# Retention in the retention and mixture-of-experts kernel: queries by feature, keys and values in one product, variances packed by head and chunk

## The edit

Queries: the query product is turned round, so that its result has the features on the partitions and the tokens along the row, and a second product with the weight's columns swapped in pairs gives each feature's partner. The rotation of the queries is then two products with a table in one instruction, and the queries are no longer transposed. Keys and values come from one product of 256 columns per tile. The variances are written by four small products into 64 columns, packed as head (32 rows) by chunk; the square root and the reciprocal work on 64 columns instead of 256; a multiplication with a chunk mask and a product spread the result back over 256 columns. Scores come first in the slot of TensorE, masking is split in two halves round the reciprocal on VectorE, the states go before the rotation, and on ScalarE the copy of the values goes before that of the output.

```diff
     pos = np.arange(SEQ, dtype=f32)
     nang = (pos[:, None] * angle[None, :]).astype(f32).astype(np.float64)
     cos, sin = np.cos(nang), np.sin(nang)
-    ct = np.zeros((P, QPS, 2, 2, DM)); st = np.zeros_like(ct)
+    kc = np.zeros((P, QPS, 2, DM)); ks = np.zeros_like(kc)
+    qcs = np.zeros((DM, QPS, 2, 2, P))
+    sign = np.where(dim % 2 == 0, -1.0, 1.0)
     for q in range(QPS):
         for a in range(2):
             ps = (2 * q + a) * P + part
             rel = (ps % CH) - CH // 2
-            for qk, sgn in ((0, 1.0), (1, -1.0)):
-                dec = gam[hf][None, :] ** (sgn * rel[:, None])
-                ct[:, q, a, qk] = cos[ps][:, dim // 2] * dec
-                st[:, q, a, qk] = sin[ps][:, dim // 2] * dec * np.where(dim % 2 == 0, -1.0, 1.0)
-    c["cos"], c["sin"] = ct.reshape(P, -1), st.reshape(P, -1)
+            up, down = (gam[hf][None, :] ** (s * rel[:, None]) for s in (1.0, -1.0))
+            kc[:, q, a] = cos[ps][:, dim // 2] * down
+            ks[:, q, a] = sin[ps][:, dim // 2] * down * sign
+            qcs[:, q, 0, a] = (cos[ps][:, dim // 2] * up).T
+            qcs[:, q, 1, a] = (sin[ps][:, dim // 2] * up * sign).T
...
     cdec = gam[hf] ** float(CH)
     c["cdecs"] = np.repeat(np.stack([0 * cdec, cdec, cdec, cdec, cdec], 1)[:, None], 32, 1).reshape(P, -1)
     c["kept"] = np.where((feat % 32 // DH)[:, None] == (np.arange(32) // DH)[None, :], cdec[:, None], 0.0)
     c["hmask"] = (feat % 32 // DH)[:, None] == np.arange(4)[None, :]
     c["causal"] = np.arange(CH)[None, :] >= (part % CH)[:, None]
-    c["heads"] = np.where(hf[:, None] == hf[None, :], 1.0 / DH, 0.0)
+    c["heads"] = np.where(hf[:, None] == np.arange(32)[None, :], 1.0 / DH, 0.0)
+    c["spread"] = (part % 32)[:, None] == hf[None, :]
...
     c["elt"] = np.broadcast_to((np.arange(NE)[None, :] < np.arange(NE)[:, None]).reshape(1, -1), (P, NE * NE))
     c["dest"] = TOPK * (part[:, None] * NT + np.arange(NT)[None, :]) - TOPK * TOK
     c["gidx"] = np.broadcast_to(np.concatenate([np.arange(NFULL), np.arange(NHALF)]), (P, NET))
-    late = ("cos", "sin", "cdecs", "kept", "hmask", "causal", "heads")
+    late = ("cos", "sin", "turns", "cdecs", "kept", "hmask", "causal", "heads", "spread", "chunk")
     c = {n: c[n] for n in sorted(c, key=lambda n: n in late)}
     at, off = {}, 0
     for n, a in c.items():
...
         wrow = sb("wrow", [P, 4, DM])
-        wqk = sb("wqk", [P, 2, DM])
-        wvc = sb("wvc", [P, DM])
+        wqq = sb("wqq", [P, 2, DM])
+        wkv = sb("wkv", [P, 2, DM])
         gwr = sb("gwr", [NE, DM])
         gwT = sb("gwT", [P, P])
         gbb = sb("gbb", [P, NE])
...
                 eng.wait_ge(sem("turned"), m + 1)
                 if due(m - 1):
                     eng.wait_ge(sem("retained"), m - 1)
-                eng.activation(qk[:, par].rearrange("p k t -> p (k t)"), BB[:], ACT.Copy).then_inc(sem("qk_kept"), 1)
+                eng.activation(qk[:, par, 1], BB[:, 0:2 * P], ACT.Copy).then_inc(sem("k_kept"), 1)
+                eng.activation(qk[:, par, 0], qkf[:, 0:2 * P], ACT.Copy).then_inc(sem("q_kept"), 1)
             def q_by_head(m, par):
-                eng.wait_ge(sem("turned"), m + 1)
+                eng.wait_ge(sem("rotated"), m + 1)
                 for hh in range(4):
-                    ins = eng.activation(qz[:, par, hh], BB[:, 0:2 * P], ACT.Identity, scale=T("hmask")[:, hh:hh + 1])
+                    ins = eng.activation(qz[:, par, hh], qkf[:, 0:2 * P], ACT.Identity, scale=T("hmask")[:, hh:hh + 1])
                 ins.then_inc(sem("qz_kept"), 1)
             def v_out(m, par):
-                eng.wait_ge(sem("v_projected"), m + 1)
+                eng.wait_ge(sem("kv_projected"), m + 1)
                 if due(m - 1):
                     eng.wait_ge(sem("deltas"), m - 1)
                     eng.wait_ge(sem("v_spread"), m - 1)
-                eng.activation(vpl[:, par].rearrange("p a d -> p (a d)"), BB[:, 0:256], ACT.Copy).then_inc(sem("v_kept"), 1)
+                eng.activation(vpl[:, par], BB[:].rearrange("p (a k d) -> p a k d", a=2, k=2)[:, :, 1], ACT.Copy).then_inc(sem("v_kept"), 1)
             def spread_v(k, par):
@@ -541,8 +547,8 @@
                 eng.wait_ge(sem("variances"), n + 1)
                 if due(n):
-                    eng.wait_ge(sem("gn_rstd"), n)
-                eng.activation(stdv[:], BST[:, 0:2 * P], ACT.Sqrt, bias=T("eps")).then_inc(sem("gn_std"), 1)
+                    eng.wait_ge(sem("gn_inverse"), n)
+                eng.activation(stdv[:], BST[:, 0:CH], ACT.Sqrt, bias=T("eps")).then_inc(sem("gn_std"), 1)
             def s_out(n):
@@ -579,12 +585,12 @@
                 if back:
                     square(n + 1)
                     r_out(n + 1, (q + 1) % 2)
-                if last:
-                    s_out(n)
                 if front:
                     v_out(n + 4, q % 2)
                     if rolled or n + 6 < NPAIR:
                         eng.dma_start(xin[:, q % 2], s_all[:, ds((n + 6) * 2, 2), :].rearrange("p a d -> p (a d)")).then_inc(sem(f"xn_T_in{q % 2}"), 16)
+                if last:
+                    s_out(n)
             eng.wait_ge(sem("tables"), 16)
             std(0)
@@ -714,19 +720,23 @@
                 eng.wait_ge(sem("weights"), 96)
                 eng.wait_ge(sem("weights_turned"), 4)
-                for w in range(2):
-                    eng.tensor_copy(wqk[:, w], BK[4 + w][:, 0:DM])
+                eng.tensor_copy(wqq[:, 0], BK[4][:, 0:DM])
+                for z in range(2):
+                    eng.tensor_copy(wqq[:, 1].rearrange("p (n two) -> p n two", two=2)[:, :, z],
+                                    BK[4][:, 0:DM].rearrange("p (n two) -> p n two", two=2)[:, :, 1 - z])
+                eng.tensor_copy(wkv[:, 0], BK[5][:, 0:DM])
                 step(eng.tensor_reduce(vmean[:], BK[6][:, 0:DM].rearrange("p (h u) -> p h u", u=DH), AX.X, ALU.add))
                 step(eng.tensor_scalar(vmean[:], vmean[:], 1.0 / DH, None, ALU.mult))
-                step(eng.tensor_tensor(wvc[:].rearrange("p (h u) -> p h u", u=DH), BK[6][:, 0:DM].rearrange("p (h u) -> p h u", u=DH),
+                step(eng.tensor_tensor(wkv[:, 1].rearrange("p (h u) -> p h u", u=DH), BK[6][:, 0:DM].rearrange("p (h u) -> p h u", u=DH),
                                        vmean[:].rearrange("p (h o) -> p h o", o=1).broadcast_to([P, NH, DH]), ALU.subtract))
                 eng.tensor_copy(bwo[:], BK[7][:, DM:2 * DM])
                 eng.tensor_scalar(wog[:], wrow[:, 3], gcol[:, 0:1], None, ALU.mult).then_inc(sem("projections"), 1)
             causal = T("causal").rearrange("p (o t) -> p o t", o=1).broadcast_to([P, 8, CH])
             kept = T("kept").rearrange("p (o v) -> p o v", o=1).broadcast_to([P, 4, 32])
-            cosT = T("cos").rearrange("p (q w) -> p q w", q=QPS)
-            sinT = T("sin").rearrange("p (q n two) -> p q n two", q=QPS, two=2)
+            cosT = T("cos").rearrange("p (q a w) -> p q a w", q=QPS, a=2)
+            sinT = T("sin").rearrange("p (q a n two) -> p q a n two", q=QPS, a=2, two=2)
+            turnsT = T("turns").rearrange("p (q k w) -> p q k w", q=QPS, k=2)
             def delta_out(m, q):
@@ -750,36 +760,45 @@
             def rotate(m, q):
-                eng.wait_ge(sem("qk_projected"), m + 1)
-                eng.tensor_tensor(t1[:], BA[:], cosT[:, q], ALU.mult).then_inc(sem("position_parts"), 1)
-                src = BA[:].rearrange("p (n two) -> p n two", two=2)
-                dst2 = t2[:].rearrange("p (n two) -> p n two", two=2)
+                eng.wait_ge(sem("q_projected"), m + 1)
+                eng.tensor_tensor(t12[:, :, 0:2 * P], BA[:].rearrange("p (k w) -> p k w", k=2), turnsT[:, q], ALU.mult).then_inc(sem("position_parts"), 1)
+                eng.wait_ge(sem("v_kept"), m + 1)
+                k = BB[:].rearrange("p (a k d) -> p a k d", a=2, k=2)[:, :, 0]
+                eng.tensor_tensor(t12[:, 0, 2 * P:].rearrange("p (a d) -> p a d", a=2), k, cosT[:, q], ALU.mult).then_inc(sem("position_parts"), 1)
+                src = k.rearrange("p a (n two) -> p a n two", two=2)
+                to = t12[:, 1, 2 * P:].rearrange("p (a n two) -> p a n two", a=2, two=2)
                 for z in range(2):
-                    eng.tensor_tensor(dst2[:, :, z], src[:, :, 1 - z], sinT[:, q, :, z], ALU.mult).then_inc(sem("position_parts"), 1)
-                eng.wait_ge(sem("position_parts"), 3 * (m + 1))
-                eng.tensor_tensor(qf[:].rearrange("p a k w -> p (a k w)"), t1[:], t2[:], ALU.add).then_inc(sem("rotated"), 1)
+                    eng.tensor_tensor(to[:, :, :, z], src[:, :, :, 1 - z], sinT[:, q, :, :, z], ALU.mult).then_inc(sem("position_parts"), 1)
+                eng.wait_ge(sem("position_parts"), 4 * (m + 1))
+                if due(m):
+                    eng.wait_ge(sem("qz_kept"), m)
+                    eng.wait_ge(sem("q_kept"), m)
+                eng.tensor_tensor(qkf[:], t12[:, 0], t12[:, 1], ALU.add).then_inc(sem("rotated"), 1)
```

(102 more changed lines are left out.)

## The computation

```python
Q = einsum('bsd,hud->bshu', x, WQ); K = ...WK; V = ...WV
Q = xpos_rotate(Q); K = xpos_rotate(K)     # pairs: (x0*cos - x1*sin, x0*sin + x1*cos)
QK = einsum('bihd,bjhd->bhij', Q, K)
scale = 1.0 - 2.0 ** (-5.0 - arange(h))
QKD = QK * decay_mask(s, scale)[None]      # scale**(i-j) where i >= j, else 0
R = einsum('bhij,bjhd->bihd', QKD, V)
R = group_norm(R, gamma, beta, h)          # (R - mean) * rsqrt(var + 1e-5) per token and head
y = R @ WO
...
x = x + s * g
```

## Where the time went without the edit

| what | value |
|---|---|
| median of three runs | 616.56 us |
| the profiled execution | 618.95 us, span 617.1 us |
| busy: TensorE (PE) | 513.4 us, 83% of the span |
| busy: VectorE (DVE) | 427.2 us, 69% |
| busy: ScalarE (ACT) | 338.1 us, 55% |
| busy: GpSimd (POOL) | 332.9 us, 54% |
| chain that ended last | PE 50%, DVE 27%, issue 11%, DMA 6% |
| retention's instructions on the chain | masking of the scores (L783) 9%, reciprocal of the deviation (L767) 4%, rotation (L758 and L754) 5% |

### Its profile

One profiled execution on the slowest core, in us unless ns is written; L12 is line 12 of the kernel. 1 busy time (PEld: TensorE's weight loads), 2 busy tenths in 40 slices (PEclk: granted clock), 3 DMA queues, 4 the chain that ended last, 5 costly groups with the idle time before them and its releaser, 6 DMA issues.

```text
span 617.1 us, 23955 instructions
## 1 busy us (share of the span) xinstructions
PE 513.4 (83%) x8787; PEld 449.4 (73%) x8787; DVE 427.2 (69%) x1217; ACT 338.1 (55%) x932; POOL 332.9 (54%) x372
## 2 busy tenths in 40 slices
PE   4867998799999999988899999999999998885000
PEld 3755766577777777766799999999999998784000
DVE  6958789699999999999444444444444457553676
ACT  5753766467777777766455444445554455454221
POOL 7730078777777777750146666566666556433000
PEclk9995899889999999999899999999999999998555
DMA  8860003932222222223167777777777768883996
GB/s 237 266 89 18 12 20 119 248 114 79 70 71 70 70 81 72 71 78 135 59 226 254 252 250 244 246 257 257 255 250 255 249 228 288 291 293 120 309 291 210
DMA packets 85563, 108.02 MB, mean 175 GB/s; under 512 B 13430, under 2 KB 67969, under 8 KB 85392
## 3 DMA queue, kind: packets, MB, share of 16 engines
q1 hardware_dynamic: 72784, 86.41, 44.5%
q0 software_dynamic: 8416, 17.13, 8.5%
q10 hardware_dynamic: 4320, 3.93, 2.0%
HBM read 33.61 MB, written 23.32 MB: 92 GB/s over the span
## 4 chain that ended last, share of the span: by engine, by line
PE 50%; DVE 27%; issue 11%; DMA 6%; SPq 3%; ACT 2%; DVEq 1%; POOL 0%; ACTq 0%; POOLq 0%
PE bank L1174 19%; PE bank L1183 18%; DVE xall L783 9%; DMA work<-y_d 4%; DVE rstd L767 4%; DVE t L758 3%; DVE t L754 2%; PE bank L1164 2%; DVE sg L748 2%; PE bank L1043 1%; PE bank L995 1%; DVE bst L693 1%; PE bank L977 1%; PE bank L1059 1%; SPq L297 1%
## 5 line engine op out<-in xcount | busy, mean ns | idle before, releaser
L467 POOL DMA_INDIRECT y_d<-work,yi x135 | 131.8, 976 | 142.9 <-DVE work L906 112.5
L445 POOL DMA_INDIRECT xs_d<-work,posu x128 | 124.8, 975 | 39.4 <-issue 38.7
L1174 PE MATMUL bank<-work 128*128 128x256 f32 (+1 forms) x632 | 133.6, 355 | 8.1 <-issue 7.1
L1183 PE MATMUL bank<-work 128*128 128x128 f32 x1080 | 133.6, 275 | 0.4 <-DVE work L900 0.4
L1183 PEld LDWEIGHTS bank<-work 128*128 128x128 f32 x1080 | 126.8, 192 | 0.6 <-DVE work L900 0.6
L1174 PEld LDWEIGHTS bank<-work 128*128 128x128 f32 x632 | 104.7, 192 | 19.7 <-issue 8.9
L900 DVE TENSOR_TENSOR work<-bank,work 128x256 f32<-128x256 f32 (+1 forms) x79 | 30.5, 386 | 123.9 <-PE bank L1183 122.4
L640 ACT ACTIVATE work<-bank,work 128x256 f32<-128x256 f32 (+1 forms) x316 | 113.9, 450 | 0.1
L633 ACT ACTIVATE work<-bank 128x256 f32<-128x256 f32 (+1 forms) x79 | 27.8, 353 | 128.7 <-PE bank L1164 128.7
L783 DVE TENSOR_TENSOR xall<-bank,tab 128x512 f32<-128x512 f32 x128 | 78.9, 674 | 0.0
L517 ACT ACTIVATE qz<-bank,tab 128x256 f32<-128x256 f32 x128 | 50.2, 475 | 27.9 <-PE bank L1030 27.9
(11 more groups left out here) (149 smaller groups left out, 774.4 us busy)
## 6 DMA issues: line engine op xcount, KB each, us to landing
work<-stagef SPq DMA_DIRECT2D x79, 578.0 KB, 3.6
work<-y_d SPq DMA_DIRECT2D x16, 512.0 KB, 5.3
work<-xs_d SPq DMA_DIRECT2D x56, 133.0 KB, 3.0
xall<-in_x SPq DMA_DIRECT2D x17, 256.0 KB, 4.0
out<-work SPq DMA_DIRECT2D x16, 256.0 KB, 3.3
xin<-s_all ACTq DMA_DIRECT2D x30, 128.0 KB
xall<-in_x SPq DMA_DIRECT2D x12, 320.0 KB, 4.1
tab<-tables SPq DMA_DIRECT2D x1, 2242.0 KB, 11.1
```

The lines of the kernel that those rows point to most:

```text
L445: eng.indirect_dma_start(xs_d, bass.IndirectOffsetOnAxis(ap=posu[:, t, k:k + 1], axis=0), xn[:, t, :], None).then_inc(sem(f"rows_sent{j % ...
L467: eng.indirect_dma_start(y_d, bass.IndirectOffsetOnAxis(ap=yi[:, b, s:s + 1], axis=0), yb[:, b, s, :], None, bounds_check=TOPK * TOK - 1, ...
L1174: mm(BS[c][:, par * ET:par * ET + rows], wb[:, b, c * P:(c + 1) * P], xT[:, par, 0:rows], start=True, stop=True).then_inc(sem("layer1"), 1)
L1183: ins = mm(bank[:, s * DM:(s + 1) * DM], hT[:, par, c, s * P:(s + 1) * P], wb[:, b, W1W + c * DM:W1W + (c + 1) * DM], start=(c == 0), stop ...
```

## On the chip

The edit cost 2.8% of the run time.

| kernel | median, us | runs | ratio to the kernel before, 95% interval |
|---|---|---|---|
| before | 616.57 | 4 | |
| after | 634.15 (632.35 to 635.53) | 4 | 1.0284 [1.0249, 1.0318] |

The change makes the kernel slower by 17.6 us, 2.8%. The profiled execution of after has a span of 630.4 us beside 617.1 us before, so the traces account for 13.3 us of it.

What follows compares the result with a forecast made beforehand. The prediction took a new ring of waits of 7.2 us per slot, against 7.01 us before, to bound retention's slots. It summed 616.6 + 4.8 (22 slots) - 2 (first slots) = 619.4 us, range 612 to 626 us.

Steps and rivals of the forecast that it cites:

- VectorE sets the pace before, and will no longer.: Retention's steady slots: VectorE, busy 96.72 of 100 us, sets the 7.01 us slot; after the change it needs about 6.3 us.
- Its slot was forecast at 6.3 us: VectorE's steady slot: reciprocal from 1.73 to an estimated 0.5 us, chunk-mask multiplication adding some 0.4 us, about 6.3 us in all.
- The rotation stays about as long.: VectorE's rotation in each retention slot was taken to last about as long as before the change.
- TensorE gains 0.1 to 0.2 us per slot, and its own work is 6.85 us.: TensorE's slot: 0.1 to 0.2 us more work; slots at its own 6.85 us were the faster case, 611 us, chance 0.28.
- A ring through the copy of the values, the keys' rotation, two masks, the small reciprocal, the spreading product and the next projections makes 7.2 us.: Retention's steady slots: a new ring of waits closes once per slot, summing to 7.2 us, 0.2 more than the old slot.
- The spreading product, priced at 0.5: TensorE's product spreading the reciprocals, counted as 0.5 us of the 7.2 us ring of waits.
- 22 slots, 0.2 us each, 4.8 us together.: Rolled loops: over about 22 retention slots, the ring's 0.2 us excess per slot costs about 4.8 us.
- Minus 2 us for the first slots, because VectorE is lighter.: First slots, where VectorE also does the routing: a lighter VectorE slot helps, 2 us taken off.
- the sum: Whole kernel: 616.6 us before, plus 4.8 us over 22 slots, minus 2 us for the first slots, giving 619.4 us.

## Looking back

### Why the prediction was right in direction and far too small in size

The main cause. The kernel lost 17.6 us because the new projections (queries by feature, keys and values in one product) close a ring of waits round the engines that is longer than any engine's own work in a slot, and because the new orders delay the first slots. With the projections an undisturbed slot lasts 7.42 us, while TensorE's own work in it is 6.92 us and VectorE is busy 6.53 us; before, a slot lasted 7.01 us, and VectorE was busy 6.98 us of it.

The shares, by four kernels that all have the new orders. The new projections cost 0.5 us per slot, whatever the group norm: with the old group norm the 17 slots go from 7.04 to 7.53 us, with the packed one from 7.10 to 7.60 us. In whole runs that is 11.3 us (622.9 to 634.15) and 8.5 us (625.7 to 634.15) of the 17.6 us lost. The new orders of the slot, put alone into the kernel before, cost 6.3 us (616.6 to 622.9). The packed variances, the part that relieves VectorE, bring nothing: 2.8 us more without the new projections, which the intervals hardly tell from none (1.006 to 1.012 against 1.011 to 1.023), and no difference with them.

Why the projections cost, with the packed group norm: the undisturbed slot grows from 6.79 to 7.42 us, and only 0.13 of these 0.63 us are work of TensorE. The wide product of keys and values takes 0.86 us from start to start where the values alone took 0.48, and two transposes fewer give back 0.22. The other 0.50 us are waits on TensorE: 0.39 ahead of the state deltas for the keys' rotation, which stands behind the merged product and behind the copy of the values that shares its result's bank, and 0.11 ahead of the spreading product for VectorE's reciprocals.

That waits set the slot, and not TensorE's work, is seen where a link of the ring is taken out. Letting VectorE rotate the keys ahead of the copy of the values, with TensorE's work unchanged, brought the undisturbed slot from 7.42 to 7.13 us; the first wait went, the second grew to 0.20 us. Leaving out the spreading product, another link, brought all 17 slots to 6.73 us, with 6.29 us of work on TensorE, and the kernel to 619.5 us. But the keys' rotation ahead of the copy won nothing in the whole kernel (634.05 us): the first slots came 4.6 us later, and beside the indirect stores its slots were still 7.48 us.

With the old group norm the undisturbed slot grows only from 7.00 to 7.22 us, with VectorE busy in 7.11 us of it; the rest of its 7.53 us came in slots beside the stores, where the scores took up to 1.73 us from start to start instead of 1.13.

The wait of one reader for the other can't be dropped as the kernel stands: keys and values lie in one PSUM bank, so that an order of the two readers or a second bank is needed (a second bank was not tried). The Trainium skill, page "PSUM — Partial Sum Buffer", section "PSUM bank collisions raise a hardware error", says that two engines may not access one bank and quadrant at the same time, two readers included, and that the hardware does not arbitrate. No run here shows such a collision; all kernels here order the two readers.

Point by point:

- *VectorE sets the pace before, and will no longer.* Right: 96.72 of 100 us busy before, 87.40 after. Its slot was forecast at 6.3 us; over the 17 slots its busy time is 6.58 us per slot (85.72 us in the 99 us from 160 to 259, at 7.60 us per slot).
- *The rotation stays about as long.* 0.2 us short: with the old group norm, from the start of the queries' part to the first mask, it takes 2.14 to 2.20 us with the new projections and 1.97 without them.
- *TensorE gains 0.1 to 0.2 us per slot, and its own work is 6.85 us.* The level was nearly right, 6.92 us; the increase was some 0.4 us: the small variance products and the spreading product take 0.25 and 0.63 us from start to start where the old variance product took 0.60, and the projections add the 0.13. TensorE's own work does not set the slot, with or without this error.
- *A ring through the copy of the values, the keys' rotation, two masks, the small reciprocal, the spreading product and the next projections makes 7.2 us.* Right in mechanism, 0.2 us short in size. In the undisturbed slot: copy with its waits 0.45, rotation 1.46, masks 1.20, reciprocal and chunk mask 1.05, spreading 0.63, carried part 0.63, queries 0.97, keys and values 1.03, together 7.42 us. The spreading product, priced at 0.5, is half of the shortfall. A second ring, from the rotation straight to the deltas on TensorE, was left out; it is 7.31 us long (the 7.42 less the wait of 0.11 ahead of the spreading product).
- *22 slots, 0.2 us each, 4.8 us together.* 22 times 0.2 is 4.4. The 17 measured ones lost 0.59 us each, 10.0 us together. 0.42 us of it is the undisturbed slot; the other 0.17 us comes only where indirect stores run beside it, and before the change there was slack in TensorE's order that took it up (7.00 us undisturbed, 7.01 beside the stores). The disturbance was not in the sum.
- *Minus 2 us for the first slots, because VectorE is lighter.* Wrong in sign: plus 5.9 us in the profiles. With the new orders alone, which the sum held at nothing, the ninth reciprocal is already 4.6 us later. The prediction went by VectorE's load there and did not follow the chain. In the one slot that was followed the two masks put ahead of the reading of the deltas start the projections 1.7 us later (55.99 to 57.67); what makes the rest is not shown.

So the sign came from the right mechanism, the ring, and the size failed on these terms: the ring (0.2 us more per slot forecast, 0.42 measured undisturbed), the disturbance beside the stores (nothing, 0.17), and the first slots with the new orders (minus 2 us, plus 5.9), which is the largest.

### What to carry to other kernels

Before relieving the busiest engine, add up the second busiest from start to start in one slot, and every ring that ties the engines: here VectorE got 0.4 us per slot back (6.97 to 6.58 us busy), TensorE's own work left 0.1 us of that at best (6.92 of 7.01), and a ring of 7.42 us took it all and more. Busy shares don't show the ring: TensorE was busy 7.06 of 7.42 us in the undisturbed slot, and yet 0.50 us of the slot were waits; a row lasts longer than the time to the next one's start (the scores 1.21 beside 1.13 us), so that it covers part of a wait. An in-order engine that waits for a neighbour's copy hands this wait on to all that stands behind it, so follow one item round all engines back to its own start and compare with the slot. A new order in a pipeline's slot also has to be walked through its first and last slots, where work is waited for that the steady slots hide.

### What the runs showed of the hardware that was not expected

The scores, 64 small products, take 1.21 to 1.32 us in the steady slots before; after, in slots beside the indirect stores, 1.23 to 1.80 us, and 1.21 us again once these have ended. The granted clock is 1.00 throughout. Busy time of the scores in slices of one long group of after (us, PE busy and instructions, PEld, clock, DMA share, GB/s):

```profile
211.50:211.70 0.20, 0.20 (x29) 0.20 (x21) 1.00 0.00 0
212.10:212.30 0.20, 0.20 (x13) 0.12 (x4) 1.00 0.88 271
212.30:212.50 0.20, 0.20 (x5) 0.09 (x4) 1.00 0.76 266
```

a slice of a group of the kernel before:

```profile
223.50:223.70 0.20, 0.20 (x31) 0.20 (x22) 1.00 1.02 338
```

and a slice of after behind the last indirect store, where the transfer of the next tokens still runs beside the scores (1.21 us):

```profile
280.50:280.70 0.20, 0.20 (x32) 0.20 (x22) 1.00 1.41 347
```

In the long group of after the rate falls from 29 to 5 instructions per slice just as the DMA engines become busy; in the other two slices a full DMA does nothing to it. So the transfer alone is not the cause. From 200 us on, all groups of after over 1.3 us have an indirect store and the transfer of the next tokens beside them; before, groups with both took 1.21 to 1.32 us. What else it takes stays open. The Trainium skill, page "SBUF — State Buffer", section "Who interferes with whom", says that a DMA never contends with a compute engine. The slice of before and the late one of after agree with it (31 and 32 instructions at DMA shares of 1.02 and 1.41); the slices of the long group only show that both came together. In the changed kernel the stretch costs at most the 0.17 us per slot named above, 3 us of the 17.6: up to 0.39 us of it vanishes in TensorE's wait for the keys' rotation, and only groups of some 1.8 us make the slot longer.
